# A Mamba block's out-projection moved from split fp32r passes to plain fp32 matmuls, and its sum of squares onto TensorE

**Profiler page.** How to read it: one execution, slowest core, us unless ns; L and a number is a source line. 1 busy time by engine, 2 the same in 40 slices (tenths; PEclk the granted TensorE clock), 3 DMA queues, 4 the chain that set the end, 5 groups by cost and what they waited for, 6 DMA issues and landing times.

```text
span 121.7 us, 2176 instructions; the slowest of 8 cores (118.4 to 121.7 us)
## 1 busy us (share of the span) xinstructions
PE 100.2 (82%) x753; PEld 89.8 (74%) x753; DVE 94.3 (77%) x203; ACT 68.6 (56%) x131; POOL 64.5 (53%) x68
## 2 busy tenths in 40 slices
PE   6769279999393999799864999884799999799991
PEld 4459179998292999599644598862596999699890
DVE  0570399289998389999999689999995797596942
ACT  4230459695932779389839718582618590129600
POOL 3200065999919586265993257659314593405600
PEclk9985955899999999999999599999769999999998
DMA  3899899100000000000000000000000000000102
GB/s 96 192 155 246 271 415 303 77 5 0 0 3 0 3 5 0 0 0 0 8 0 0 0 0 0 8 0 0 0 0 0 5 0 0 0 5 30 56 0 86
DMA packets 3034, 5.99 MB, mean 49 GB/s; under 512 B 464, under 2 KB 1616, under 8 KB 2896
## 3 DMA queue, kind: packets, MB, share of 16 engines
q1 hardware_dynamic: 3024, 5.86, 16.5%
HBM read 5.34 MB, written 0.52 MB: 48 GB/s over the span
## 4 chain that ended last, share of the span: by engine, by line
DVE 31%; PE 19%; POOL 16%; issue 14%; DMA 9%; SPq 6%; ACT 4%; DVEq 0%; POOLq 0%
PE bank L264 12%; DMA bo<-in_bout 9%; DVE acc L618 4%; DVE xn L406 4%; DVE decay L794 4%; PE bank L894 4%; DVE hid_lo L493 3%; PE bank L890 2%; DVE dec L714 2%; POOL wb_lo L306 2%; POOL stage_io L325 2%; POOL wi_lo L317 2%; SPq L1002 2%; POOL eA L971 2%; POOL rstd L376 1%
## 5 line engine op out<-in xcount | busy, mean ns | idle before, releaser
L264 PE MATMUL bank<-xt_hi,wa_hi 128*128 128x256 f32 x64 | 19.9, 328 | 5.8 <-ACT hidf L480 3.1
L264 PEld LDWEIGHTS bank<-xt_hi,wa_hi 128*128 128x128 f32 x64 | 14.3, 224 | 6.9 <-ACT hidf L480 3.3
L264 PE MATMUL bank<-xt_hi,wa_lo 128*128 128x256 f32 x64 | 19.2, 316 | 0.0
L480 ACT ACTIVATE hidf<-bank,prm 128x256 f32<-128x256 f32 x32 | 13.3, 467 | 10.2 <-PE bank L264 6.7
L264 PE MATMUL bank<-wb_hi,hid_hi 128*128 128x256 f32 x64 | 18.4, 288 | 0.4 <-DVE hid_lo L493 0.3
L264 PE MATMUL bank<-wb_lo,hid_hi 128*128 128x256 f32 x64 | 17.9, 279 | 0.0
L264 PE MATMUL bank<-wb_hi,hid_lo 128*128 128x256 f32 x64 | 17.8, 279 | 0.0
L493 DVE TENSOR_TENSOR hid_lo<-hidf,hid_hi 128x512 fp32r<-128x512 f32 x14 | 13.8, 991 | 3.8 <-ACT hid_hi L487 3.8
L264 PE MATMUL bank<-xt_lo,wa_hi 128*128 128x256 f32 x64 | 14.6, 313 | 0.0
L264 PEld LDWEIGHTS bank<-xt_hi,wa_lo 128*128 128x128 f32 x64 | 14.5, 226 | 0.0
L618 DVE SCALAR_TENSOR_TENSOR acc<-bank,prm,acc 128x255 f32<-128x255 f32 (+5 forms) x30 | 13.6, 467 | 0.0
(11 more groups left out here) (135 smaller groups left out, 268.9 us busy)
## 6 DMA issues: line engine op xcount, KB each, us to landing
stage_io<-in_win SPq DMA_DIRECT2D x1, 1152.0 KB, 12.9
stage_ab<-in_wa SPq DMA_DIRECT2D x4, 256.0 KB, 6.0
stage_ab<-in_wb SPq DMA_DIRECT2D x2, 512.0 KB, 12.2
X<-in_x SPq DMA_DIRECT2D x4, 128.0 KB, 3.3
stage_io<-in_wout SPq DMA_DIRECT2D x1, 512.0 KB, 12.6
out<-X SPq DMA_DIRECT2D x4, 128.0 KB, 1.7
cst<-in_cst SPq DMA_DIRECT2D x1, 384.5 KB, 12.2
wgr<-in_wg SPq DMA_DIRECT2D x1, 256.0 KB, 9.6
```

What stands on the lines that cost most here:

```text
L264: ins = pe.matmul(dst, lhs(a, k), rhs(b, k), start=begin and n == 0, stop=end and n == len(passes) - 1)
L480: ins = a.activation(hidf[n % 2][:, m, :], src[:, m * SEQ:(m + 1) * SEQ], func, bias=prm[:, Q_B0 + 2 * p + m:Q_B0 + 2 * p + m + 1])
```

**Old kernel.**

| what | us |
|---|---|
| time, median of 3 runs | 123.05 (122.6 to 124.34) |
| the profiled execution's own time | 123.48 |
| its span, slowest of 8 cores | 121.7 |
| span of the other cores | 118.4 to 121.5 |
| busy PE / PEld / DVE / ACT / POOL | 100.2 / 89.8 / 94.3 / 68.6 / 64.5 |

**Computes.**

```python
def _L0_attn_ref(hidden_states, W_in, conv_w, conv_b, A_log, D_skip, dt_bias, norm_w, W_out):
    ...                                   # in-projection, convolution, scan over time -> ys
    y = ys.transpose(1, 0, 2, 3) + D_skip[None, None, :, None] * x
    y = y.reshape(b, l, D_INNER)          # 512 features
    y = y * jax.nn.silu(gate)
    var = jnp.mean(y * y, axis=-1, keepdims=True)
    y = y * jax.lax.rsqrt(var + EPS) * norm_w
    return jnp.einsum('bld,do->blo', y, W_out)     # 512 -> 256

x = L0_attn_hidden_states                 # (16, 256, 256), fp32
x = x + 0.5 * _L0_ffn_ref(_layernorm(x), ...)
x = x + _L0_attn_ref(_layernorm(x), ...)
x = x + 0.5 * _L0_ffn_ref(_layernorm(x), ...)
```

**Patch.** The gated tile yg and the scaled weights st_wo go into the out-projection as they are, as four fp32 matmuls that accumulate, in place of twelve fp32r ones. The splits of W_out (ScalarE, GpSimd) and of yg (ScalarE, GpSimd, once VectorE) are gone. The sum of squares is four accumulating fp32 matmuls of the squared blocks with the ones, in place of GpSimd's two additions and one matmul. On TensorE three of the four out-projections are ahead of their sum of squares now; (0, 1) stays behind it, as before. The squares get a buffer of their own.

```diff
         def act_square(a, s, c):
             a.wait_ge(mx["yg"], s * TPS + c + 1)
-            if s == 0:
-                a.wait_ge(wo_split[1], 1)
-            a.activation(sq[c], yg[c][:, :], ACT.Square).then_inc(mx["sq"], 1)
+            if s:
+                filled(a, "MS", s - 1, c)
+            a.activation(sq[c][:, :], yg[c][:, :], ACT.Square).then_inc(mx["sq"], 1)
...
-        def pool_squares(g, s, c):
-
-            n = s * TPS + c
-            g.wait_ge(mx["sq"], n + 1)
-            g.tensor_tensor(sq[c][:, 0:2 * P], sq[c][:, 0:2 * P], sq[c][:, 2 * P:4 * P], ALU.add).then_inc(mx["ssq0"], 1)
-            g.wait_ge(mx["ssq0"], n + 1)
-            g.tensor_tensor(ssq[c][:, :], sq[c][:, 0:P], sq[c][:, P:2 * P], ALU.add).then_inc(mx["ssq"], 1)
 
         def pe_ms(pe, s, c):
 
             dst, done = fill(pe, "MS", s, c)
             pe.wait_ge(ones_set, 3)
-            pe.wait_ge(mx["ssq"], s * TPS + c + 1)
-            pe.matmul(dst[:, 0:1], ssq[c][:, :], ones[:, :], start=True, stop=True).then_inc(done, 1)
+            pe.wait_ge(mx["sq"], s * TPS + c + 1)
+            for q in range(NQ):
+                ins = pe.matmul(dst[:, 0:1], sq[c][:, q * P:(q + 1) * P], ones[:, :], start=(q == 0), stop=(q == NQ - 1))
+            ins.then_inc(done, 1)
 
         def pe_out(pe, s, c):
 
             dst, done = fill(pe, "O", s, c)
-            pe.wait_ge(wo_split[1], 1)
-            y_split(pe, s, c)
-            product(pe, dst[:, 0:D], lambda a, k: y2[c][a][:, k * P:(k + 1) * P], lambda a, k: wo2[a][:, k, :],
-                    range(NQ)).then_inc(done, 1)
+            pe.wait_ge(wo_scaled, 1)
+            pe.wait_ge(mx["yg"], s * TPS + c + 1)
+            for q in range(NQ):
+                ins = pe.matmul(dst[:, 0:D], yg[c][:, q * P:(q + 1) * P], st_wo[:, q * D:(q + 1) * D],
+                                start=(q == 0), stop=(q == NQ - 1))
+            ins.then_inc(done, 1)
...
             pe_bc(pe, 1)
+            pe_out(pe, 0, 0)
             pe_ms(pe, 0, 0)
-            pe_out(pe, 0, 0)
             pe_ms(pe, 0, 1)
...
+            pe_out(pe, 1, 0)
             pe_ms(pe, 1, 0)
-            pe_out(pe, 1, 0)
+            pe_out(pe, 1, 1)
             pe_ms(pe, 1, 1)
-            pe_out(pe, 1, 1)
...
-            act_wo_hi(a)
...
-            act_y_hi(a, 0, 0)
             act_square(a, 0, 1)
-            act_y_hi(a, 0, 1)
...
-            act_y_hi(a, 1, 0)
             act_square(a, 1, 0)
...
-            act_y_hi(a, 1, 1)
...
             dve_mean_square(v, 1, 0)
-            y_lo(v, 1, 1)
             hidden_lo(v, 2, 1)
...
             matrix(g, 0, 1, 1)
-            pool_wo_lo(g)
-            pool_squares(g, 0, 0)
-            y_lo(g, 0, 0)
-            pool_squares(g, 0, 1)
-            y_lo(g, 0, 1)
             pool_rms(g, 0, 0)
...
-            y_lo(g, 1, 0)
-            pool_squares(g, 1, 0)
-            pool_squares(g, 1, 1)
             pool_rms(g, 1, 0)
```

More of the change, by code:

```diff
@@ L75 @@
 MATRIX_BY_POOL = ((0, 0, 1), (0, 1, 0), (0, 1, 1), (1, 0, 1), (1, 1, 1))
-Y_SPLIT_BY_DVE = ((1, 1),)
 NORMED_BY_ACT = (3,)
@@ L133, in macaron @@
         WI = [sb(f"wi_{part}", n_wi, F32R) for part in ("hi", "lo")]
-        WO = [sb(f"wo_{part}", n_wo, F32R) for part in ("hi", "lo")]
         wa2 = [w[:, :].rearrange("p (m k n) -> p m k n", m=NPAIR, k=KD) for w in WA]
@@ L137, in macaron @@
         wi2 = [w[:, :].rearrange("p (m k n) -> p m k n", m=NWT, k=KD) for w in WI]
-        wo2 = [w[:, :].rearrange("p (k n) -> p k n", k=NQ) for w in WO]
         prm = sb("prm", Q_END)
@@ L198, in macaron @@
         yg = [sb(f"yg{c}", DI) for c in range(TPS)]
-        sq = [stage_io[:, n_wi + c * DI:n_wi + (c + 1) * DI] for c in range(TPS)]
-        ssq = [sb(f"ssq{c}", P) for c in range(TPS)]
-        y2 = [[sb(f"y{c}_{part}", DI, F32R) for part in ("hi", "lo")] for c in range(TPS)]
+        sq = [sb(f"sq{c}", DI) for c in range(TPS)]
         yr, yv = eA[:, 0:NTILE], eA[:, NTILE:2 * NTILE]
@@ L244, in macaron @@
             "wi_in", "wo_in", "params_in", "identity_in", "consts_in", "biases_in", "gate_in", "stored"))
-        wa_split, wi_split, wo_split = ([sem(f"{w}_{part}_done") for part in ("hi", "lo")] for w in ("wa", "wi", "wo"))
+        wa_split, wi_split = ([sem(f"{w}_{part}_done") for part in ("hi", "lo")] for w in ("wa", "wi"))
         wb_hi_done, wb_lo_done = sem("wb_hi_done"), [sem(f"wb_lo{e}_done") for e in range(NEXP)]
@@ L251, in macaron @@
         mx = {e: sem(f"mix_{e}") for e in (
-            "acc", "tap", "bc", "silu", "xd", "bwcp", "m", "m_pool", "yg", "sq", "yhi", "ssq0", "ylo", "ylo_dve", "ssq", "yr")}
+            "acc", "tap", "bc", "silu", "xd", "bwcp", "m", "m_pool", "yg", "sq", "yr")}
         def product(pe, dst, lhs, rhs, ks, low_rhs=None, begin=True, end=True):
@@ L283, in act_warm @@
             a.wait_ge(ones_set, 2)
-            a.activation(ssq[0][:, 0:1], ones[:, :], ACT.Gelu)
+            a.activation(sq[0][:, 0:1], ones[:, :], ACT.Gelu)
         def act_wa_hi(a, p):
@@ L325, in pool_wo_scale @@
             g.tensor_tensor(w, w, prm[:, Q_NW:Q_NW + NQ].unsqueeze(2).broadcast_to([P, NQ, D]), ALU.mult).then_inc(wo_scaled, 1)
[L327 to L336, removed]
         def pool_gate(g):
@@ L915, in dve_gated @@
             v.tensor_tensor(y4, y4, gs[s][:, :, c * P:(c + 1) * P], ALU.mult).then_inc(mx["yg"], 1)
-        def act_y_hi(a, s, c):
-            a.wait_ge(mx["yg"], s * TPS + c + 1)
-            a.activation(y2[c][0][:, :], yg[c][:, :], ACT.Copy).then_inc(mx["yhi"], 1)
         def act_square(a, s, c):
             a.wait_ge(mx["yg"], s * TPS + c + 1)
-            if s == 0:
-                a.wait_ge(wo_split[1], 1)
-            a.activation(sq[c], yg[c][:, :], ACT.Square).then_inc(mx["sq"], 1)
[L927 to L938, removed]
-        def pool_squares(g, s, c):
-            n = s * TPS + c
-            g.wait_ge(mx["sq"], n + 1)
-            g.tensor_tensor(sq[c][:, 0:2 * P], sq[c][:, 0:2 * P], sq[c][:, 2 * P:4 * P], ALU.add).then_inc(mx["ssq0"], 1)
-            g.wait_ge(mx["ssq0"], n + 1)
-            g.tensor_tensor(ssq[c][:, :], sq[c][:, 0:P], sq[c][:, P:2 * P], ALU.add).then_inc(mx["ssq"], 1)
+            if s:
+                filled(a, "MS", s - 1, c)
+            a.activation(sq[c][:, :], yg[c][:, :], ACT.Square).then_inc(mx["sq"], 1)
         def pe_ms(pe, s, c):
```

**Outcome.** Slower: a run takes 2.4% more time than it did.

| | before | after |
|---|---|---|
| time, median of 10 runs each, us | 123.21 (122.39 to 124.79) | 125.99 (125.14 to 131.27) |
| ratio, 95% interval | | 1.0241 (1.019 to 1.0291) |
| the profiled execution's own time, us | 123.48 | 125.14 |
| its span, slowest of 8 cores, us | 121.7 | 123.3 |
| busy PE / DVE / ACT / POOL, us | 100.2 / 94.3 / 68.6 / 64.5 | 103.8 / 89.2 / 65.5 / 52.9 |

What follows compares the result with a forecast made beforehand. No engine alone limits: VectorE sets the pace from 60 to 90 us, TensorE has no gap from 92 to 101. Terms -1.1 + 1.7 - 0.3 give about +0.3 us; with unsummed smaller savings, 122.9 us, range 120.9 to 125.0.

Steps and rivals of the forecast that it cites:

- -1.1 us for the first sequence (s = 0): s = 0: 1.5 us gained at L714 passes on, the second 1.5 us mostly does not; 1.1 us carried out.
- +1.7 - 0.3 = +1.4 us for the second (s = 1): s = 1, TensorE the path: last power starts some 1.7 us later, removed contention gives back about 0.3 us.
- the unlisted 0.4 us: Elsewhere in the kernel: smaller contention savings not in the sum, for which the time was put at 122.9 us.
- The relief: VectorE beside GpSimd's splits: without them the L714 operation returns about 1.5 us and later ones about another 1.5 us.
- The second half of the relief: s = 0: the second 1.5 us mostly lost, VectorE's mean of (0, 0) waiting behind 1.75 + 0.56 us on TensorE.
- The projections: TensorE, each tile: four plain fp32 matmuls take 1.75 us where twelve fp32r ones take 1.45, so 0.3 us more.
- The small matmuls: TensorE, each tile's sum of squares: one single-column matmul of 0.14 us becomes four, 0.56 us, so 0.4 us more.
- The step that failed most: s = 1: two tiles cost TensorE 1.4 us; last power some 1.7 us later; about 0.3 us given back.
- The half clock: TensorE, parts of 66 to 90 us: plain fp32 projections double in cost, about 125.6 us; slower by over 2% given 0.14.

**Why the prediction was wrong.**

The prediction was 122.9 us with a range up to 125.0, and no change as the likeliest case; the kernel took 125.99 us, 1.0241 (1.019 to 1.0291) of before.

Its sum had -1.1 us for the first sequence (s = 0), +1.7 - 0.3 = +1.4 us for the second (s = 1), nothing between the two, and from the 123.35 us that this gives a further 0.4 us taken off for savings that it did not list. By the profiles, mean of eight cores, the first stretch gave -0.5 us (the half clock told of below took the rest), the second +2.4, and +0.5 came between them, +2.4 in all. No run shows the unlisted 0.4 us.

**The main cause.** The sum of squares on TensorE, in the order that the change gives it, costs more than the removed splits give. With the out-projection half of the change alone (plain fp32 products, the squares still added by GpSimd, old order) the kernel took 120.53 us, 0.970 of before. With the four small matmuls on TensorE as well, but still ahead of each projection, it took 123.81 us, 0.9926. With them behind the projections, which is the change, 1.0241. So by the ratios the change is a gain of 3.0% and a loss of 5.4%, of which 2.3% come with the small matmuls themselves and 3.1% with their place. The two add to each other: with one small matmul per sum in the new place the ratio was 0.9877, so the place alone costs 1.8% and the four matmuls alone 2.3%, and 1.3% come only with both. By the profiles the gain is 2.7 us and the loss 5.1, of which 1.4 only with both.

**The relief: right.** I had read a 128x16 operation of VectorE that took 1.82 us beside GpSimd's split of W_out, against 0.16 us alone, as a wait for GpSimd. After the change it takes 0.15 us, and on the six cores that ran at full clock there in the kernel before, the time from the first matmul of y of tile (0, 0) to the first product of s = 0 fell from 8.45 us to 7.0, the 1.5 us of the prediction. The Trainium skill, "SBUF — State Buffer", section "SBUF: two separate sides", says that GpSimd and some VectorE operations share a port pair as "an exclusive lock, not a bandwidth split". The trace agrees: with only the subtractions left out, an operation of 0.16 us that started at 70.00 us, beside a GpSimd addition from 69.88 to 70.61, took 0.64 us. Before what TensorE takes back, the prediction had 1.5 + 1.5 + 0.3 = 3.3 us of relief; leaving the subtractions out and nothing else gave 3.3 us by the ratio (0.9736) and 3.0 by the profiles. That this agrees so closely is in part luck, as 0.4 of the 3.0 us is half clock that two cores of the kernel before had ahead of their first product.

**The second half of the relief is lost behind TensorE: right.** I had said that VectorE's mean of tile (0, 0) would wait for a projection and four small matmuls. In the changed kernel VectorE stood idle for 1.97 us for it. The stretch from the first product of s = 0 to the projection of tile (0, 1) is 3.41 us with the squares on GpSimd, 4.45 with the small matmuls in the old order and 4.86 or more in the new one; in the kernel before it was 4.43 on most cores. So 1.0 us of relief is there to be had, and 1.4 us is given back.

**The projections: right.** Four plain fp32 matmuls of 256 columns took 1.80 us at full clock, twelve fp32r ones 1.51; +0.3 us as forecast.

**The small matmuls: mis-sized.** I took four times the 0.14 us that one takes up to the next start, 0.56 us. Four in a row took 0.79 to 0.81 us, 0.20 us each, so one that stands alone between wide ones is no measure for a row of them. That is 0.25 us per tile more than in the sum. The Trainium skill, "TensorE: Matmul & The Clock Gate", section "Weight-path perf modes — Fast Weight Load (FWL) and DoubleRow", says that the fast load of weights is not used for fp32. Each of these matmuls loads 128 columns of weights to stream a single one; no run here splits the 0.20 us between the two.

**The step that failed most: the s = 1 products.** For the two projections and the two sums of the second sequence I took +1.4 us of TensorE time, +1.7 us for the start of the last power, and then 0.3 us back. The products took 5.54 us against 3.24, +2.3 us: 0.5 for the two projections (3.71 us with them alone), 1.3 for the two sums (5.05 with these as well, in the old order), and 0.5 that I had not seen. The first product of the next layer writes the PSUM bank that holds the last sum. Before, a projection stood between the two and hid VectorE's read of it; now TensorE waits for that read (0.25 us idle on the slowest core). On the slowest cores the last power started 5.56 us behind the start of the products, against 3.05, so +2.5 us and not +1.7. What the missing splits give back from the end of the products to the end of the span (21.63 to 21.1 us with the sums in the old order) is used up: 21.71 us with the new order. Putting the s = 1 sums first again took off the 0.5 us in the products and 0.65 us behind them.

**The half clock: named as the slow case, true in part.** I gave 125.6 us for projections at half clock, and took them as the whole of the slow side. In the change the projection of tile (0, 1) took 2.67 to 3.41 us on four of eight cores, 0.65 us over 1.80 in the mean of eight. But the plain fp32 projections are not what brings it: with them alone every core took 1.80 us. It came in the two kernels that run the four small matmuls of (0, 0) and the four of (0, 1) without a projection between them (11 of 16 cores in one profiled execution each), and in none of the five others that were made (0 of 40 cores). That sequence is not the only way to it: of the kernel before, two of eight cores had a part of the same projection at half clock, after TensorE had stood idle for 1.1 us in front of the sum of (0, 1), and four others had the same idle time and kept the full clock. On one core where it fell, TensorE had counted as busy for 1.86 of the 2.11 us of those eight small matmuls and all of the next 0.91 us. With one small matmul per sum, in the same order and with the same wait of 0.25 us between the two sums, all eight cores stayed at full clock; so that order and that wait are not enough without the other small matmuls. Why the clock falls, and why on some cores only, is not shown.

**What stays open.** Between the first matmul of y of tile (1, 0) and the first s = 1 product all kernels, the one before too, have stretches at half clock: on all eight cores of the change, on four of eight with the old order. The mean is 10.00 us with the old order and 10.74 with the new, and single cores run from 9.3 to 11.5. In the change the excess lies on the four cores that kept the full clock in the projection of (0, 1): 11.20 us in the mean, against 10.29 on the four that had lost it there. Whether these 0.74 us belong to the order or to the draw of one execution is not settled.

By the profiles the new order costs 2.9 us: 1.5 us of waits (0.41 in s = 0, 0.49 in the s = 1 products, 0.62 behind them), and most of the rest where TensorE ran at half clock. By the ratios it is 3.9 us, but by the times as measured only 2.2 us (125.99 and 123.81). The ratios rest on the kernel before, which took 123.21 us when it was run beside the change and 124.46 us beside the kernel with the old order. So the cost of the order is known as 2 to 4 us, and the loss in all as 4.4 to 5.4% (125.99 against 120.53 us, or by the ratios). Of the clock only the part in s = 0 was isolated: putting the order of s = 0 back alone took the ratio from 1.0241 to 1.0103, 1.7 us, of which 0.41 are waits.

**What to carry to other kernels.**

Work taken from GpSimd was worth here what it freed on VectorE, and that is found by comparing the same small operation with and without a GpSimd neighbour, over all stages and not only where it is longest. Before moving a reduction to TensorE, count it on the engine that holds the path there: four matmuls of one column cost 0.8 us a tile here, nearly half of the 1.80 us of a whole projection. A short product whose result starts a chain across engines belongs ahead of the long product that runs beside that chain, above all when its PSUM bank is the next to be filled.

**What the runs showed of the hardware that I had not expected.**

- A plain fp32 product of 128x512 by 512x256 in four matmuls takes 1.80 us and twelve fp32r matmuls take 1.51, so giving up the three-way split cost TensorE only 20% here.
- Four single-column fp32 matmuls in a row take 0.80 us; one between wide neighbours takes 0.14 up to the next start.
- The granted clock fell to half (2.4 to 1.2 GHz) while TensorE counted as busy: on one core it was busy for 0.91 of 0.91 us right ahead of the drop and for 1.86 of 2.11 us before that.
